# An attention and mixture-of-experts kernel: order of fills, maxima rows, stack loads, v products and masks

## The edit

GpSimd makes one fill before the first root of the input's norm and three between the two roots. The maxima rows of halves 0 and 1 are issued half by ScalarE and half by GpSimd, and the loads of stacks 2 and 3 are issued after these rows have landed. The first two v products and their copies are made before the placement (in place of two dummy products). The columns of q and k are reordered, so that one stack load covers 32 partitions where two parts follow each other (12 loads a group where there were 18). Where two heads share a bank, one mask product covers both. The order of expert loads starts one half earlier. The placement multiplies all 128 rows.

```diff
@@ constants
+V_FIRST = NBLK // 2 // NT
+ROWS_BY_TWO = 2
@@ attention_schedule
-    others = [("qk", n) for n in range(QK_FIRST, len(QK_ORDER))] + [("v", n) for n in range(NBLK // 2)]
+    others = [("qk", n) for n in range(QK_FIRST, len(QK_ORDER))] + [("v", n) for n in range(V_FIRST, NBLK // 2)]
@@ build
-    qk_dram = nc.dram_tensor("qk_scratch", (2, 2, D, S), F32, kind="Internal").ap()
+    qk_dram = nc.dram_tensor("qk_scratch", (2, 2, 2, P, S), F32, kind="Internal").ap()
...
-        LOADS = 3 * 2 * (NT + 1) * 16
+        LOADS = 2 * 2 * (NT + 1) * 16
...
+        def rows_placed(eng, n):
+            both = min(n + 1, ROWS_BY_TWO)
+            eng.wait_ge(s_row_a, 16 * 2 * both)
+            eng.wait_ge(s_row, 16 * (2 * both + 4 * (n + 1 - both)))
+
+        def place_maxima(eng, n, pars, signal):
+            g, qh = HALVES[n]
+            eng.wait_ge(s_ml, n + 1)
+            for par in pars:
+                for row in range(2):
+                    at = par * BAND + ROWS + row
+                    eng.dma_start(qs[at:at + 1, qh, g * PAIRS:(g + 1) * PAIRS].bitcast(F32),
+                                  mhl[par * PAIRS * SUB:(par + 1) * PAIRS * SUB, row].bitcast(F32)
+                                  ).then_inc(signal, 16)
@@ sync
-                    r = skip if n < QK_FIRST else 0
                     for part, src in enumerate(qk):
-                        sp.dma_start(qk_dram[c // 2, part, c % 2 * P + r:(c % 2 + 1) * P, t * TILE:(t + 1) * TILE],
-                                     src[r:, c // 2, t * TILE:(t + 1) * TILE].bitcast(F32)).then_inc(s_qkst, 16)
+                        sp.dma_start(qk_dram[c // 2, c % 2, part, :, t * TILE:(t + 1) * TILE],
+                                     src[:, c // 2, t * TILE:(t + 1) * TILE].bitcast(F32)).then_inc(s_qkst, 16)
...
-                    for which, order in ((0, (0, 1, 0)), (1, (0, 0, 1))):
-                        for par in range(2):
-                            for row, part in enumerate(order):
-                                src = qk_dram[which, part, g * HG * DH:(g + 1) * HG * DH].rearrange(
-                                    "(a b d) n -> b d a n", b=2, d=DH)[par]
-                                rows = slice(par * BAND + row * DH, par * BAND + (row + 1) * DH)
+                    own = slice(g % 2 * HG * S, (g % 2 + 1) * HG * S)
+                    for which, blocks in ((0, ((0, 0, 2), (2, 0, 1))), (1, ((0, 0, 1), (1, 0, 2)))):
+                        both = qk_dram[which, g // 2].rearrange("q (d h) n -> (q d) (h n)", h=2 * HG)[:, own].rearrange(
+                            "r (a b n) -> r b a n", b=2, n=S)
+                        for row, part, count in blocks:
+                            for par in range(2):
+                                src = both[part * DH:(part + count) * DH, par]
+                                rows = slice(par * BAND + row * DH, par * BAND + (row + count) * DH)
...
-                        if step.args[0] == len(QK_ORDER) - 1:
-                            load_stacks(2)
-                            load_stacks(3)
-                    if step.kind == "negate" and step.args[0] == 2:
+                    if step.kind == "negate" and step.args[0] < 2:
+                        n, = step.args
+                        rows_placed(sp, n)
+                        load_stacks(n + 2)
+                    if step.kind == "negate" and step.args[0] == 1:
                         sp.wait_ge(s_set, 5)
                         load_expert(0)
@@ gpsimd
-                n_x.root(pool, 0)
-                n_x.root(pool, 1)
-                pool.wait_ge(n_x.shift, NT)
...
+                fill(1)
+                n_x.root(pool, 0)
+                pool.wait_ge(n_x.shift, 1)
+                fill(3)
+                n_x.root(pool, 1)
+                pool.wait_ge(n_x.shift, NT)
+                fill(FILLS * (NG - 1) - filled)
...
-                        place_maxima(step.args[0])
+                        place_maxima(pool, step.args[0], (0, 1) if step.args[0] >= ROWS_BY_TWO else (1,), s_row)
@@ vector
                 split_qk(0, ps[:, 2])
                 split_qk(1, ps[:, 3])
+                dve.wait_ge(s_vones, 1)
+                dve.wait_ge(s_bv, 16)
+                copy_v(0, ps[:, 6])
                 split_x(1)
+                copy_v(1, po)
                 split_qk(2, ps[:, 4])
                 split_qk(3, ps[:, 5])
...
-                        after(dve, s_row, 64 * n)
+                        if n:
+                            rows_placed(dve, n - 1)
@@ scalar
+                    if step.kind == "negate" and step.args[0] < ROWS_BY_TWO:
+                        place_maxima(act, step.args[0], (0,), s_row_a)
@@ tensor
-                                             qk[part][rows, which, t * TILE:(t + 1) * TILE], start=part == 0,
+                                             qk[part][:, which, t * TILE:(t + 1) * TILE], start=part == 0,
...
                 qk_product(0, ps[:, 2])
                 qk_product(1, ps[:, 3])
+                v_product(0, ps[:, 6])
                 transposes(1, n_x, ps_x, s_xT)
-                turn(TILE, 2)
+                v_product(1, po)
                 pe.wait_ge(s_xl, 2 * KC)
                 qk_product(2, ps[:, 4])
                 qk_product(3, ps[:, 5])
+                pe.wait_ge(s_vc, V_FIRST)
                 pe.wait_ge(s_placer, 1)
                 place_stacks(0)
                 place_stacks(1)
...
                     for i, par in enumerate(pars):
-                        o = heads(step, pars, 0, wide)[:, i]
-                        last = pe.matmul(o, lhs(par), rhs(par), start=True, stop=mask_at is None)
-                        if mask_at is not None:
-                            last = pe.matmul(o[:, mask_at:mask_at + P], m[0][:], m[1][:], start=False, stop=True)
+                        last = pe.matmul(heads(step, pars, 0, wide)[:, i], lhs(par), rhs(par), start=i == 0,
+                                         stop=mask_at is None and par == pars[-1])
+                    if mask_at is not None:
+                        count = len(pars)
+                        last = pe.matmul(heads(step, pars, mask_at, mask_at + P), m[0][:], m[1][:].rearrange(
+                            "p (o n) -> p o n", o=1).broadcast_to((P, count, P)), start=False, stop=True)
...
-                            pe.wait_ge(s_row, 64 * (n + 1))
+                            rows_placed(pe, n)
@@ kernel (host)
+    by_head = np.arange(2 * D).reshape(4, 2 * HG, DH).swapaxes(1, 2).reshape(2 * D)
+    order = np.concatenate([by_head, np.arange(2 * D, 3 * D)])
+    w1, b1 = w1[:, order], b1[order]
```

More of the change, by code:

```diff
@@ L376, in build @@
                   for part in range(2))
-        place_stage = stage[0:HG * DH, 1, 0:2 * PLACES * P]
-        place_flat = ks[0:HG * DH, H - 2:H].rearrange("p h n -> p (h n)")[:, 0:2 * PLACES * P]
+        place_stage = stage[:, 1, 0:2 * PLACES * P]
+        place_flat = ks[:, H - 2:H].rearrange("p h n -> p (h n)")[:, 0:2 * PLACES * P]
         place = place_flat.rearrange("p (a m) -> p a m", m=P)
@@ L451, in build @@
         s_mT, s_mh, s_ml, s_row = sem("maxT"), sem("neg_max_hi"), sem("neg_max_lo"), sem("max_rows")
+        s_row_a = sem("max_rows_by_scalar_queue")
         s_s, s_exp, s_pv, s_on = sem("second_scores"), sem("exped"), sem("values"), sem("attn_raw_done")
@@ L509, in _ @@
                 sp.dma_start(spread_stage, spread_in).then_inc(s_mask, 16)
-                skip = HG * DH
                 def store_qk(n):
@@ L595, in _, with fill @@
                 pool.wait_ge(s_set, 2)
-                n_x.root(pool, 0)
-                n_x.root(pool, 1)
-                pool.wait_ge(n_x.shift, NT)
                 filled = 0
[L600 to L603, removed]
+                def fill(count):
+                    nonlocal filled
+                    for _ in range(count):
+                        g, i = divmod(filled, FILLS)
+                        if (g, i) == (NG - 2, 0):
+                            pool.wait_ge(s_pl, NT * PLACES)
+                        dst, value = list(fills(g + 1))[i]
                         after(pool, s_fill, filled)
@@ L606, in _ @@
                         filled += 1
-                pool.wait_ge(s_fill, FILLS * (NG - 1))
+                    pool.wait_ge(s_fill, filled)
+                fill(1)
[5 more added lines that the diff above has]
+                fill(FILLS * (NG - 1) - filled)
                 def split_inverse(n):
@@ L625, in gather_sums @@
                     pool.dma_start(sums[:, n % 2], on[DH::SLOT, n % 2]).then_inc(s_sum, 16)
[L627 to L636, removed]
                 def low(n):
@@ L703, in split_qk, with copy_v @@
                                              ).then_inc(s_ql, 1)
+                def copy_v(n, src):
+                    dve.wait_ge(s_v, n + 1)
+                    for b in range(2):
+                        last = dve.tensor_tensor(vs[:, 2 * n + b, 0:H * VW].rearrange("p (h e) -> p h e", h=H)[:, :, 0:DH],
```

(12 more changed lines are left out.)

## The program it belongs to

```python
x = x + layernorm(attention(layernorm(x)))     # 16 heads of 16, causal, S = 1024
x = x + layernorm(ffn(layernorm(x)))

# attention
y = x @ W1 + b1                                # q, k, v of each head
w = (q @ k.T) / 4, masked below the diagonal; w = softmax(w)
attn = (w @ v) @ W2 + b2
# ffn: 16 experts and a shared one, the best 8 by sigmoid(gate) + bias, weights times 2.826
y = sum_e combine[e] * down_e(silu(gate_e(x)) * up_e(x)) + shared(x)
```

## Baseline

| | |
|---|---|
| time, median of 3 (us) | 536.94 |
| time of the profiled execution (us) | 536.24 |
| its span on the slowest core (us) | 534.4 |
| TensorE matmul busy (us, share) | 500.0, 94% |
| VectorE busy | 354.6, 66% |
| ScalarE busy | 201.3, 38% |
| GpSimd busy | 192.1, 36% |
| chain that ended last | PE 76%, POOL 9%, DVE 7%, DMA 3%, ACT 2%, issue 2% |
| of it POOL k_stack L605 and q_stack L605 (fills) | 4%, 2% |
| GpSimd issues of maxima rows L634, halves 0 and 1 | from 53.11 and from 71.30 us |
| GpSimd fills L605 | 19.30 to 52.8 us from the start, one each 1.86 us |

### One profiled run, no edit

The page is one execution under the profiler, slowest core; times in us unless marked ns, Lnnn a source line. Parts: engine busy times, 40 slices in busy tenths (PEclk is TensorE's granted clock), DMA queues, the critical chain, the costliest instruction groups (busy, mean ns, idle before and its releaser), DMA issues.

```text
span 534.4 us, 7866 instructions; the slowest of 8 cores (530.6 to 534.4 us)
## 1 busy us (share of the span) xinstructions
PE 500.0 (94%) x2960; PEld 393.4 (74%) x2960; DVE 354.6 (66%) x715; ACT 201.3 (38%) x366; POOL 192.1 (36%) x231
## 2 busy tenths in 40 slices
PE   6799878999899899999999999999999999999991
PEld 3479565676657554688788888888888888888881
DVE  2569883469984984175759666665766667566666
ACT  3441236564363668532322323232232323323233
POOL 2699112232322253112207955324552255400002
PEclk9999798999999999999999999999999999999997
DMA  7149792002000011200000230111101110000002
GB/s 182 45 100 256 130 169 64 3 4 62 3 3 3 1 63 33 88 2 0 2 1 15 105 118 2 60 59 60 53 8 60 59 60 1 0 2 0 1 1 79
DMA packets 14733, 26.15 MB, mean 49 GB/s; under 512 B 6204, under 2 KB 8904, under 8 KB 14696
## 3 DMA queue, kind: packets, MB, share of 16 engines
q1 hardware_dynamic: 13272, 25.43, 17.8%
q0 software_dynamic: 1280, 0.21, 0.5%
q10 hardware_dynamic: 144, 0.00, 0.0%
HBM read 21.14 MB, written 4.19 MB: 47 GB/s over the span
## 4 chain that ended last, share of the span: by engine, by line
PE 76%; POOL 9%; DVE 7%; DMA 3%; ACT 2%; issue 2%; ACTq 0%; SPq 0%; POOLq 0%
PE banks L274 54%; PE banks L1095 13%; PE banks L1192 6%; POOL k_stack L605 4%; DMA q_stack<-neg_max 2%; POOL q_stack L605 2%; PE banks L1097 2%; DVE max L863 1%; POOL q_stack L634 1%; DMA x<-in_x 1%; ACT probs L994 1%; ACT normed L317 1%; DVE probs L809 1%; DVE norm_x_stats L754 1%; DVE norm_y_stats L295 0%
## 5 line engine op out<-in xcount | busy, mean ns | idle before, releaser
L274 PE MATMUL banks<-xT_hi,k_stack 128*128 128x512 f32 x544 | 176.7, 396 | 1.1 <-issue 0.8
L274 PEld LDWEIGHTS banks<-xT_hi,k_stack 128*128 128x128 f32 x544 | 102.3, 188 | 24.9 <-issue 1.7
L863 DVE TENSOR_REDUCE max<-banks 128x1 f32<-128x512 f32 (+3 forms) x160 | 94.0, 627 | 35.6 <-PE banks L1097 24.3
L994 ACT ACTIVATE probs<-banks 128x512 f32<-128x512 f32 (+2 forms) x160 | 82.4, 559 | 82.0 <-PE banks L1097 63.5
L274 PE MATMUL banks<-xT_lo,k_stack 128*128 128x512 f32 x272 | 107.5, 395 | 0.0
L274 PEld LDWEIGHTS banks<-k_stack 128*128 128x128 f32 x816 | 101.9, 190 | 4.3 <-DVE k_stack L793 0.9
L274 PE MATMUL banks<-k_stack 128*128 128x256 f32 x816 | 103.2, 282 | 0.8 <-DVE k_stack L793 0.7
L1016 ACT ACTIVATE probs<-banks 128x512 f32<-128x512 f32 x68 | 40.6, 598 | 162.4 <-PE banks L274 162.3
L787 DVE SCALAR_TENSOR_TENSOR probs<-probs,banks 128x512 f32<-128x512 f32 x68 | 46.7, 686 | 81.7 <-ACT probs L1016 81.6
L649 POOL TENSOR_TENSOR k_stack<-w_stage,one 128x512 fp32r<-128x512 f32 x39 | 45.1, 1155 | 113.7 <-PE banks L274 113.7
L1095 PE MATMUL banks<-q_stack,k_stack 128*128 128x512 f32 (+2 forms) x192 | 69.7, 408 | 7.4 <-DMA q_stack<-neg_max 6.0
(11 more groups left out here) (120 smaller groups left out, 466.3 us busy)
## 6 DMA issues: line engine op xcount, KB each, us to landing
w_stage<-in_w SPq DMA_DIRECT2D x18, 768.0 KB, 4.8
q_stack<-qk_scratch SPq DMA_DIRECT2D x36, 64.0 KB, 2.9
k_stack<-qk_scratch SPq DMA_DIRECT2D x18, 128.0 KB, 4.8
qk_scratch<-qk_hi SPq DMA_DIRECT2D x4, 256.0 KB, 6.4
qk_scratch<-qk_lo SPq DMA_DIRECT2D x4, 256.0 KB, 6.3
out<-x SPq DMA_DIRECT2D x4, 256.0 KB, 2.2
x<-in_x SPq DMA_DIRECT2D x2, 256.0 KB, 4.1
x<-in_x SPq DMA_DIRECT2D x1, 512.0 KB, 9.7
```

The costliest lines, as they stand in the source:

```text
L274: last = pe.matmul(out, a(c), b(c), start=(c == 0 and n == 0), stop=(c == chunks - 1 and n == 2))
L863: dve.tensor_reduce(m[:, par[0]:par[-1] + 1, pr, i % SUB], heads(step, par, 0, seen(n, i, part)), AX.X, ALU.max).then_inc(s_mx, 1)
L994: act.activation(pt[:, key % PROBS, 2 * pr + par[0]:2 * pr + par[-1] + 1, 0:w], heads(step, par, wide - w, wide), ACT.Exp, scale=float(DH) ...
```

## A guess before measuring

The prediction took two hand-overs of maxima rows to set the order of work, with VectorE's reduces setting the pace for much of that stretch; 6.5 us there plus 3.5 from masks, 10 us, gave 527.0 us, range 521.5 to 532.5.

## Measured

Run time went down by 1.0%.

The changed kernel took 532.71 us (median of five runs, 531.16 to 533.38) beside 536.61 us for the kernel before on the same chip: a ratio of 0.990, 95% interval 0.988 to 0.992, which makes 5.3 us of 536.6; the two medians are 3.9 us apart. Every kernel here also has a slower state in some executions; medians are over all runs and ratios over the fast ones alone, so the two can differ. In a later series on another chip the same kernel took 529.66 us beside 538.31 us, a ratio of 0.9835 (0.981 to 0.986), 8.9 us.

What follows compares the result with a forecast made beforehand.

Steps and rivals of the forecast that it cites:

- the two hand-overs of the maxima rows: Waits of TensorE for maxima rows of halves 0 and 1; shortening them was to gain 6.5 us, not 10.
- Masks: Two-head scores: one wide mask makes three weight-load steps of four, 64 times; 7 us at most, half taken, 3.5 us.
- The first hand-over: First maxima rows, ready at 51.5 us, issued at 53.1 after GpSimd's fills; TensorE idle 2.4 us; earlier fills remove that delay.
- The second hand-over: Second maxima rows, issued from 71.3 us, share DMA engines with loads of stacks 2 and 3; TensorE idle 3.55 us.
- A cap by VectorE: VectorE idle only 2.2 us in 60 to 71 and 5.3 in 71 to 84, so its reduces limit the gain.
- The v products: Two v products fill idle TensorE time before the placement and leave the loop; their copy delays x's split about 0.7 us.
- The forecast's way to the slower side: Held stack 3 loads and maxima issued from ScalarE stall first scores and exponentials: 3 us added, 540 us; slower, chance 0.04.

## Review

### Why the prediction was right in direction and too large

The forecast was 527.0 us, from a gain of 10 us: 6.5 at the two hand-overs of the maxima rows and 3.5 from the masks. Measured were 532.7 us, 0.2 us above the range of 521.5 to 532.5 as it stands; by the ratio to the kernel before, 0.990 of the 536.94 us that the forecast started from, it is 531.6 us, just inside. The gain was 5.3 us by the ratio, about half of the forecast (3.9 us between the medians), and 8.9 us by the ratio in a second series on another chip.

The main cause of the measured gain is two parts, each shown alone on one chip against the same kernel before. The wide mask product alone took 534.1 us against 537.5, 3.4 us faster. The maxima rows on two queues with the stack loads held back took 535.7, 2.7 us faster by the ratio and 1.9 by the medians. That they add up in the new kernel is an inference; no run undoes both and leaves the rest.

**Masks, 3.5 us expected: the size was met, by a share that was guessed.** A pair of scores with two masks took four loads of weights, 0.11 to 0.12 us apart, 0.47 us in all; with the wide mask it takes three and 0.35 us. Halves 3 to 7 of the attention took 93.1 us with the masks alone and 95.4 before. That half of the 7 us would show, because VectorE and ScalarE set the pace elsewhere, was a guess, and that it came out at 3.4 us is in part luck. The Trainium skill, "TensorE: Matmul & The Clock Gate", section "Step-by-step: what each phase is for", says that TensorE can pull a load of weights ahead of matmuls in flight. The trace agrees: in the kernel before, the load for a mask starts at 51.34 us and takes 0.19 us, beside the score product that runs from 51.28 for 0.33 us. Still one load starts only 0.11 to 0.12 us after the one before it, and a pair takes as long as its loads.

**The first hand-over, set by the fills: wrong.** This is the step that failed. The forecast read a chain in which the last fill released the rows, and took 2.4 us of wait for it, to go when the fills ended early. The reading holds for the issue in the slowest core before (fill to issue 0.30 us), but not for what ending the fills early would bring. The idle time of TensorE before the first product that needs rows was 1.8 us before on the mean of the cores, and with the fills early 2.3 us in one profile of the new kernel and 1.7 in the other; with the old fills put back in the new kernel it was 1.5 us, and the time 530.2 us against 529.7. With the fills left late and only rows and loads changed it was 0 us on all eight cores: there GpSimd issued its share of the rows in 1.3 us and not 2.3, and they landed 1.7 us after issue, as the stores of q and k had drained. In the new kernel's slowest core the DMA engines were still at those stores, of over 10 us each, and the 4 KB landed 5.4 us after issue. The two queues do not help against that. The Trainium skill, "DMA: Bandwidth & Descriptors", section "Issuing engines are not separate DMA queues", says that transfers started by different engines run on the same 16 DMA engines, and that starting them from several saves only the time of issue. The trace agrees: the rows from ScalarE and from GpSimd both landed behind the queue engine's stores, the last at 57.4 us.

**The second hand-over, held up by the stack loads: right.** No core of the new kernel waited for the second rows, nor with rows and loads alone changed.

**A cap by VectorE: right, and set too high.** The forecast had read 6.0 us of idle time and 3.4 us of lost clock, 9.4 us (it says 10), and took 6.5 because VectorE was nearly full. With rows and loads alone there was no wait for rows and the granted clock was 1.00 in 51 to 84 us on all cores, and the gain was 2.7 us: VectorE made 25 reduces in a row without a gap for 13.9 us. Time and clock given back to TensorE buy little where VectorE sets the pace. And in the new kernel the clock did not all come back: on its slowest core it was 0.83 and 0.87 in 60 to 71 and 71 to 84 us, 0.81 and 0.90 on that of the kernel before.

**The v products, a price of 0.7 us for about 3 us of work out of the loop (two products of 1.5 us each in the trace): too low a price.** Their copy held up the split of x, so TensorE's idle time before the products of the second token tile grew from 1.1 us or less to 2.0 us on every core, with no dummy products in it, and on three or four of eight cores the clock stood at 0.66 or 0.67 in the next 5 us. The first maxima came 1.3 us later than with the products in the loop, 0.6 us more than the price, and the time to the next half's maxima was then 1.7 us shorter. With the v products put back the kernel took 530.9 us against 529.7, intervals overlapping.

**What was missed: a new wait, and a gain beside it.** The stack loads held back until the second rows land pushed the 1.5 MB of expert weights behind them from 72 us to 78.5 us, and so into the gather of 8 KB of sums, which landed 6.0 us after its issue. VectorE stood for 4.9 us (mean of the cores) at the reciprocal of the sums, with its next reduces behind it, and TensorE after it for 0.9. With only the expert loads held until the sums had landed, the gather took 2.2 us, VectorE's wait was 0.7 us, and the time from half 2's to half 3's maxima 1.1 to 1.3 us shorter. The forecast's way to the slower side named the held loads, but as a stall of first scores, not of the sums. Against it stood the 12 wider loads in place of 18, which the forecast gave no time: with the old layout put back the time from half 2's to half 3's maxima was 20.0 us and not 18.0 or 18.2.

Open stays why the same kernel gained 5.3 us in one series and 8.9 in the other; the two executions that were profiled took 531.2 and 531.7 us, so their traces cannot show it. Open too is why the last stores of q and k took up to 10.8 us in the new kernel and 5.6 to 7.7 us before: with 1.05 MB more written in the kernel before they took 5.4 to 7.7 us, and with the old layout put back in the new kernel 7.2 to 9.6. Not tried were the held loads without the second queue, and the new kernel on the chip of the old layout.

### What to carry to other kernels

A fill or copy that releases a transfer in the chain may hide a second limit that ends just after it: look at how long the transfer takes to land and what else is on the DMA engines before pricing the earlier issue. Holding back a large load frees one small transfer and may put the load on the next: list every small transfer that a following engine waits for in order. And measure the kernel itself again beside its variants; here two variants looked 3 and 4 us better than it had been in an earlier series, until it was measured again.

### What the runs showed of the hardware

A 4 KB transfer landed in 1.7 us with the DMA engines idle and in 5.4 us behind 256 KB stores issued from another queue; an 8 KB gather took 6.0 us behind 768 KB loads and 2.2 us without them. Stores of 256 KB took 6.4 us on the slowest core before and 10.6 us on that after, the core's rate falling from about 400 to 200 GB/s at the same full DMA share. After 2.0 us of idle time TensorE ran at 1.2 GHz for part of the next 5 us (granted clock 0.66, 512-column matmuls 0.43 us apart and later 0.23) on some cores and at 2.4 GHz throughout (1.00) on others of the same execution. The cores with the low clock had their first maxima ready at 51.6 us on the mean and the others at 50.4, in the second series 51.6 and 50.2: the low clock went with 1.3 to 1.4 us on one core and nothing on the next, while the slowest core sets the time.
